# Token layer norms: adding channel tiles in pairs on GpSimd and VectorE ahead of TensorE's sums

### Which function is being tuned?

```python
def _ln_t(v, eps=1e-5):
    m = jnp.mean(v, axis=-1, keepdims=True)
    s = jnp.var(v, axis=-1, keepdims=True)
    return (v - m) / jnp.sqrt(s + eps)

# layer 0
x = x + conv_ssm(group_norm(x), ...)
# layer 1
t = _to_tokens(x)                                   # 8 x 1024 tokens x 512 channels
t = t + attention(_ln_t(t), qkv_w, qkv_b, proj_w, proj_b)     # 8 heads of 64
t = t + ffn(_ln_t(t), fc1_w, fc1_b, fc2_w, fc2_b)   # low Haar band -> 2048 hidden -> back
```

### Which lines change?

For each half of each norm, GpSimd adds T tiles 0 and 1 into an LSQ slot as soon as their residuals are in, and VectorE adds tiles 2 and 3 behind its residual additions; TensorE sums these two results for the mean. For the variance ScalarE writes four tiles of squares as before; GpSimd adds the squares of tiles 0 and 1, VectorE those of tiles 2 and 3 in its list just before the scaling, and TensorE sums the two results. In norm 1 the second half's add of squares stands behind the low band of the first half in VectorE's list. Three semaphores order it.

```diff
--- before.py
+++ after.py
@@ -354,6 +354,9 @@
         out_dve = signal("out_dve", 8)
         tn_pe = signal("tn_pe", 4)
         tn_sq = signal("tn_sq", 4)
+        pair_pool = signal("pair_pool", 4 * 2)
+        pair_dve = signal("pair_dve", 4)
+        squares_dve = signal("squares_dve", 4)
         tn_dve = signal("tn_dve", 4 * 8)
         tn_act = signal("tn_act", 4 * 6)
         v_pe = signal("v_pe", KT)
@@ -777,17 +780,19 @@
                             mm.then_inc(out_pe.sem, 1)
 
                     def token_means(which, i, cs):
+                        k = which * 2 + i
                         pe.wait_ge(*(out_dve, proj_dve)[which](4 * i + 4))
-                        for ct in range(CT):
-                            mm = pe.matmul(ps[:, 4 * i, :], ones_c[:], T[:, ct, cs], start=ct == 0, stop=ct == CT - 1)
-                        mm.then_inc(tn_pe.sem, 1)
+                        pe.wait_ge(*pair_pool(2 * k + 1))
+                        pe.matmul(ps[:, 4 * i, :], ones_c[:], LSQ[:, CT * i, :], start=True, stop=False)
+                        pe.wait_ge(*pair_dve(k + 1))
+                        pe.matmul(ps[:, 4 * i, :], ones_c[:], LSQ[:, CT * i + 1, :], start=False, stop=True).then_inc(tn_pe.sem, 1)
 
                     def token_variances(which, i):
                         k = which * 2 + i
-                        for ct in range(CT):
-                            pe.wait_ge(*tn_act(6 * k + ct + 1))
-                            mm = pe.matmul(ps[:, 4 * i + 1, :], ones_c[:], LSQ[:, CT * i + ct, :], start=ct == 0, stop=ct == CT - 1)
-                        mm.then_inc(tn_sq.sem, 1)
+                        pe.wait_ge(*pair_pool(2 * k + 2))
+                        pe.matmul(ps[:, 4 * i + 1, :], ones_c[:], LSQ[:, CT * i, :], start=True, stop=False)
+                        pe.wait_ge(*squares_dve(k + 1))
+                        pe.matmul(ps[:, 4 * i + 1, :], ones_c[:], LSQ[:, CT * i + 2, :], start=False, stop=True).then_inc(tn_sq.sem, 1)
 
                     def values(n):
 
@@ -1414,6 +1419,15 @@
                             nc.vector.scalar_tensor_tensor(out=T[:, ct, cs], in0=ps[:, 4 * i + ct, :], scalar=bias(ct), in1=T[:, ct, cs],
                                                            op0=ALU.add, op1=ALU.add).then_inc(done.sem, 1)
 
+                    def add_pair(which, i, cs):
+
+                        dve.wait_ge(*(out_dve, proj_dve)[which](4 * i + 4))
+                        nc.vector.tensor_tensor(LSQ[:, CT * i + 1, :], T[:, 2, cs], T[:, 3, cs], ALU.add).then_inc(pair_dve.sem, 1)
+
+                    def add_squares(which, i):
+                        dve.wait_ge(*tn_act(6 * (which * 2 + i) + 4))
+                        nc.vector.tensor_tensor(LSQ[:, CT * i + 2, :], LSQ[:, CT * i + 2, :], LSQ[:, CT * i + 3, :], ALU.add).then_inc(squares_dve.sem, 1)
+
                     def token_center(which, i, cs):
                         k = which * 2 + i
                         dve.wait_ge(*(out_dve, proj_dve)[which](4 * i + 4))
@@ -1436,10 +1450,14 @@
                     gate(second, second_cs)
                     dve.wait_ge(*x_in(32))
                     add_residual(first, first_cs, range(CT), *out_steps)
+                    add_pair(0, first, first_cs)
                     token_center(0, first, first_cs)
                     add_residual(second, second_cs, range(CT), *out_steps)
+                    add_pair(0, second, second_cs)
+                    add_squares(0, first)
                     token_scale(0, first, first_cs)
                     token_center(0, second, second_cs)
+                    add_squares(0, second)
                     token_scale(0, second, second_cs)
 
 
@@ -1508,9 +1526,12 @@
                             k_low_again(h + 2)
                     proj_steps = (proj_pe, lambda ct: o_b[:, ct:ct + 1], proj_dve)
                     add_residual(first, first_cs, range(CT), *proj_steps)
+                    add_pair(1, first, first_cs)
                     add_residual(second, second_cs, range(1), *proj_steps)
                     token_center(1, first, first_cs)
                     add_residual(second, second_cs, range(1, CT), *proj_steps)
+                    add_pair(1, second, second_cs)
+                    add_squares(1, first)
                     token_scale(1, first, first_cs)
 
                     def low_band(i, cs):
@@ -1525,6 +1546,7 @@
 
                     token_center(1, second, second_cs)
                     low_band(first, first_cs)
+                    add_squares(1, second)
                     token_scale(1, second, second_cs)
                     low_band(second, second_cs)
                     dve.wait_ge(*ll_dve(8))
@@ -1610,6 +1632,18 @@
                         if odd == 0 and 0 <= c < 4:
                             add_reverse(c)
 
+                    def add_pairs(which):
+
+                        for i, cs in CHUNKS:
+                            k = which * 2 + i
+                            pool.wait_ge(*(out_dve, proj_dve)[which](4 * i + 2))
+                            if which == 0 and i == 0:
+                                pool.wait_ge(*x_in(32))
+                            nc.gpsimd.tensor_tensor(LSQ[:, CT * i, :], T[:, 0, cs], T[:, 1, cs], ALU.add).then_inc(pair_pool.sem, 1)
+                            pool.wait_ge(*tn_act(6 * k + 2))
+                            nc.gpsimd.tensor_tensor(LSQ[:, CT * i, :], LSQ[:, CT * i, :], LSQ[:, CT * i + 1, :], ALU.add).then_inc(pair_pool.sem, 1)
+
+                    add_pairs(0)
                     for h in range(HEADS):
                         for kt in range(1, KT):
                             i = KT * h + kt
@@ -1620,6 +1654,7 @@
                                 pool.wait_ge(*den_pool(7 * h + kt - 1))
                             sums = DEN[:, h % 2, :]
                             nc.gpsimd.tensor_tensor(sums, PR[:, 0, :] if kt == 1 else sums, PR[:, i % 4, :], ALU.add).then_inc(den_pool.sem, 1)
+                    add_pairs(1)
```

### Where does the old version spend its time?

One profiled execution on the slowest core, in us unless ns is written; L12 is line 12 of the kernel. 1 busy time (PEld: TensorE's weight loads), 2 busy tenths in 40 slices (PEclk: granted clock), 3 DMA queues, 4 the chain that ended last, 5 costly groups with the idle time before them and its releaser, 6 DMA issues. The chain is left out here.

```text
span 6444.2 us, 51336 instructions
## 1 busy us (share of the span) xinstructions
PE 5621.0 (87%) x17632; PEld 2508.4 (39%) x17632; DVE 4505.9 (70%) x5738; ACT 2496.7 (39%) x3252; POOL 3072.8 (48%) x1460
## 2 busy tenths in 40 slices
PE   6879988799878998789988899878997789977899
PEld 3333443434334343343433444334443344433434
DVE  3985559865597665966569665696647967479574
ACT  2533335333353333533335333453424434244332
POOL 0863418544185442844338353383534825248352
PEclk9999999999999999999999999999999999999999
DMA  3420024100141002410024100240003400034001
GB/s 122 147 79 0 4 79 147 69 1 27 64 150 59 0 27 73 150 50 0 27 86 147 39 1 26 99 150 24 1 26 106 153 14 1 30 113 146 10 1 39
DMA packets 101755, 401.01 MB, mean 62 GB/s; under 512 B 11465, under 2 KB 12513, under 8 KB 96865
## 3 DMA queue, kind: packets, MB, share of 16 engines
q1 hardware_dynamic: 101440, 397.20, 17.7%
HBM read 379.16 MB, written 17.99 MB: 62 GB/s over the span
## 5 line engine op out<-in xcount | busy, mean ns | idle before, releaser
L1594 POOL TENSOR_TENSOR arena<-arena 128x1024 f32<-128x1024 f32 x512 | 1204.2, 2358 | 1605.9 <-DVE arena L1323 1468.0
L1622 POOL TENSOR_TENSOR arena<-arena 128x1024 f32<-128x1024 f32 x448 | 1078.9, 2408 | 1483.7 <-ACT arena L1238 1431.0
L1323 DVE TENSOR_TENSOR_SCAN arena<-arena,ps 128x512 f32<-128x512 f32 x1024 | 1279.5, 1250 | 0.2
L677 PE MATMUL ps<-arena,ident 128*128 128x512 f32 x2048 | 1004.4, 611 | 81.7 <-POOL arena L1594 81.7
L1057 ACT ACTIVATE arena<-arena,vecs 128x1024 f32<-128x1024 f32 x512 | 587.2, 1147 | 700.1 <-DVE arena L1323 662.4
L1466 DVE TENSOR_REDUCE maxima<-ps 128x1 f32<-128x1024 f32 x512 | 607.7, 1221 | 245.0 <-PE ps L841 240.4
L1238 ACT ACTIVATE arena<-ps 128x1024 f32<-128x1024 f32 x512 | 519.4, 1024 | 667.2 <-PE ps L864 649.3
L1303 DVE TENSOR_TENSOR ps<-arena,ps 128x512 f32<-128x512 f32 x1024 | 699.6, 684 | 34.3 <-PE ps L652 33.6
L652 PE MATMUL ps<-scans,sel 96*128 96x512 bf16 x1024 | 371.6, 393 | 331.5 <-DVE arena L1323 301.3
L862 PE MATMUL ps<-qk_parts 128*128 128x512 f32 x2048 | 623.1, 426 | 24.8 <-DVE arena L1479 14.8
L677 PEld LDWEIGHTS ps<-arena,ident 128*128 128x128 f32 x2048 | 387.0, 194 | 414.5 <-issue 269.8
(11 more groups left out here) (161 smaller groups left out, 7471.9 us busy)
## 6 DMA issues: line engine op xcount, KB each, us to landing
arena<-c_rows SPq DMA_DIRECT2D x552, 512.0 KB, 3.7
arena<-in_x SPq DMA_DIRECT2D x34, 1024.0 KB, 8.7
arena<-in_c SPq DMA_DIRECT2D x16, 1024.0 KB, 6.4
arena<-in_fc SPq DMA_DIRECT2D x8, 2048.0 KB, 13.4
out<-arena SPq DMA_DIRECT2D x32, 512.0 KB, 2.8
arena<-in_proj SPq DMA_DIRECT2D x9, 1024.0 KB, 4.8
arena<-in_fc SPq DMA_DIRECT2D x1, 4096.0 KB
wqkv<-in_qkv SPq DMA_DIRECT2D x1, 3072.0 KB
```

The lines of the kernel that those rows point to most:

```text
L677: mm = pe.matmul(out, ident[:], HC[:, u % 3, BANK * k:BANK * k + BANK], start=False, stop=n == N_STATE - 1)
L1323: ins = nc.vector.tensor_tensor_scan(h[:, cs][:, w], DECAY[:, u % 2, cs][:, w], ring(t)[:, w], start, ALU.mult, ALU.add)
L1594: ins = nc.gpsimd.tensor_tensor(HC[:, u % 3, :], H[:, u % 3, :], CB[:, j % 3, :], ALU.mult)
L1622: nc.gpsimd.tensor_tensor(sums, PR[:, 0, :] if kt == 1 else sums, PR[:, i % 4, :], ALU.add).then_inc(den_pool.sem, 1)
```

### How long did it take before?

| | |
|---|---|
| time, median of 3 runs | 6444.13 us (6443.85 to 6449.7) |
| the profiled execution, its own time | 6445.83 us |
| its span | 6444.2 us |
| TensorE matmul busy | 5621.0 us (87%) |
| VectorE busy | 4505.9 us (70%) |
| GpSimd busy | 3072.8 us (48%) |
| ScalarE busy | 2496.7 us (39%) |
| in 455 to 506 us (norm 0, first image): TensorE, VectorE, ScalarE, GpSimd busy | 43.61, 22.05, 11.06, 0.00 us of 51.00 |
| in 780 to 818 us (norm 1, first image): the same | 35.54, 18.09, 8.58, 0.00 us of 38.00 |

### Did it help?

The edit hardly moved the run time (-0.29%).

The changed kernel takes 6426.25 us (median of 7 runs, 6421.19 to 6432.09) against 6444.13 us before (median of 7 runs, 6441.93 to 6449.7). The ratio is 0.9971, with a 95% interval of 0.9959 to 0.9983: 18 us faster, clear of the noise but less than half of the 40 that were forecast. The profiled execution took 6425.61 us, its span is 6424.0 us against 6444.2.

The account below looks back on a forecast made before the run. At the token norms TensorE, working in program order, was taken as nearly the only engine at work; savings of 3.8 and 1.1 us made 4.9 us for each of eight images, some 40 us: 6404 us, likely 6393 to 6417.

Parts of the forecast that it names:

- Cost of a matmul, 0.87 us: At the token norms, a TensorE matmul of 512 f32 columns costs 0.87 us; two instead of four save 1.73 us a sum.
- First norm, 3.8 us an image: First half's variance sum ends 2.1 us earlier despite waiting for VectorE, next variances save 1.73 us: 3.8 us an image.
- GpSimd's add, 1.2 us, ready in time: In the first norm, GpSimd's half-width adds take about 1.2 us and are ready just before TensorE asks.
- Second norm, second half, 1.1 us saved: Sum of squares behind VectorE's low band ends at 811.75 us, last variance near 812.7 instead of 813.79: 1.1 us saved.
- The way it could be slower, a GpSimd add of 5 us: GpSimd add beside VectorE takes 5 us; each norm's last variance waits 3.5 us more: about 6455 us, slower at chance 0.03.
- The shift carries to the end: Nothing behind either norm waits for a transfer, so the 4.9 us an image, some 40 us, should carry to the end.

### Why was the prediction right in direction and twice too large?

**The main cause of the gain** is the first norm: there TensorE's sums of two instead of four tiles shorten the chain. With the pairs in the first norm alone the kernel took 6420.1 us against 6442.6 for the kernel before on the same chip, a ratio of 0.9966 (0.9954 to 0.9979), as much as the whole change (0.9971); in its trace 14.6 of 22.4 us lie in that norm and the attention behind it, the rest in parts that weren't changed. **The main cause of the missing gain** is the second norm, forecast at 1.1 us saved an image: with the pairs there alone the kernel was slower, 6453.46 us, a ratio of 1.0019 (1.0009 to 1.0029). There TensorE, idle for 5.37 instead of 1.71 us, ran the last variance sum at half its clock, and VectorE's adds slowed down beside GpSimd's.

**Cost of a matmul, 0.87 us.** Held where the clock was full. A mean sum takes 1.9 to 2.0 us from first start to end where it took 3.60 to 3.70.

**First norm, 3.8 us an image.** Right in its order of waits: TensorE stood 1.32 us until VectorE's sum of squares was there, and 2.17 us before the first value matmuls; the first image's attention projection started 3.45 us earlier. Over eight images the stretch from the out convolution to that projection fell by 24.4 us, not by 30.4. In three images TensorE's granted clock fell to 0.50 (1.2 instead of 2.4 GHz) behind those two new waits, and the first value tile took 5.40 instead of 3.70 us. The forecast took each wait at its own length and left out what the engine does after it. The stretch behind, attention, fell by 8.5 instead of 13.8 us, and in the same three images took 285.1 us where most others took 282.1. With filler matmuls, whose results nobody reads, in the two waits both stretches together fell by 11.0 us, and yet the total (6423.2 us) by only 3, which isn't clear of the noise; stretches that weren't edited took 9.4 us more in that trace. So what these falls cost in the total stays open.

**GpSimd's add, 1.2 us, ready in time.** The time was right (1.27 us), and no sum of the first norm waited for it. In the second norm's second half TensorE did wait for it: the first square was written about 0.6 us after ScalarE began at 803.89 us, and the first matmul began only at 806.52, once the second square was there and added, 2.0 us later. That wait didn't end the chain, as VectorE's sum of squares came later still (0.35 us of waiting at 808.94), but it lengthened TensorE's idle time.

**Second norm, second half, 1.1 us saved.** This step failed. The forecast moved VectorE's low band and the last variance sum forward at their old lengths. Timed from VectorE's first subtraction of the mean in that norm, its scaling of the second half was forecast at 23.79 + 1.73 - 1.1 = 24.4 us and came at 26.40, a miss of 2.0 us, 15 to 16 us over eight images, of the 22 that separate 6404 and 6426. Two mis-sized terms make up nearly all of these 2.0 us:

- *TensorE's clock, 0.95 us.* Before, the first of four matmuls started as soon as the first square was written, so TensorE stood idle for 1.71 us only. With pairs the mean sum in front is 1.7 us shorter, and the variance sum can't begin before two squares are written and added, 2.0 us more: 5.37 us of idle time. The granted clock then read 0.50 in a window where it had been 1.00, and a matmul took 2.07 us instead of 1.02. With five unread matmuls in the gap a matmul took 1.12 us, and the scaling came at 25.46 us; in three of eight images, where waits of 1.08 and 1.30 us remained, the clock fell all the same. The Trainium skill, TensorE: Matmul & The Clock Gate, "What's actually happening", says "the default state is throttled, and activity releases the throttle". The trace agrees: 0.50 behind the idle time, 1.00 in five of eight images once the filler matmuls stood there.
- *VectorE beside GpSimd, 0.76 us.* Two low-band adds, each of two SBUF tiles, took 2.05 us together instead of 1.29 while GpSimd added two SBUF tiles, and VectorE's sum of squares stood behind them. With the five matmuls kept and GpSimd's add taken out, the two took 1.28 or 1.29 us in all eight images, though the transfers ran no slower (437 GB/s, against 404 to 415 in the changed kernel), and the scaling came at 24.69 us. The Trainium skill, SBUF — State Buffer, "SBUF: two separate sides", says that a VectorE operation with two SBUF inputs and a GpSimd operation that reads SBUF take a shared pair of ports as an exclusive lock, and that the loser is blocked for the whole instruction. The trace fits, within the rough spans of GpSimd: its add ran from 805.19 to 806.46 us, and the two adds, begun at 805.57, ended at 807.62, where 1.29 us would have ended them at 806.86; one of the two took 1.45 us, the other its usual 0.68. The trace before could have told: an operation of VectorE on two SBUF tiles in attention took 0.69 us alone and 1.61 to 1.76 beside GpSimd's softmax sums.

About 0.3 us an image is left, which no run took apart. With both causes taken away the kernel took 6408.08 us. That it comes so near the 6404 forecast is partly luck: against the changed kernel's trace it gained 12.9 us in the second norm, but also 6.1 us in the scan part, which wasn't changed and where nothing had been forecast.

In the traces the second norm's second half misses the forecast by 15.1 us over eight images. The first norm and attention miss by another 11.3 us, and 7.6 us were gained behind the second norm, where the forecast had nothing.

**The way it could be slower, a GpSimd add of 5 us.** It didn't come about (1.27 us). Its own terms, two waits of 3.5 us less 4.9 us in each of eight images, add up to about 6461 us and not to 6455. The forecast looked for GpSimd's danger in its own duration; it lay in what its add did to VectorE beside it and in the idle TensorE.

**The shift carries to the end.** Roughly, and not for each part alone. The part from the last low band to the second feed-forward product even gained 5.1 us: the clock had fallen there in six of eight images before (27.86 against 26.18 us), and in three after.

### What carries over to other kernels?

Before taking work off TensorE, write down how long it will stand idle before the next matmul, and price those that follow at the half clock; here 3.7 us more of idle time cost 0.95 us an image, and with the slowed adds (0.76 us) that turned a forecast saving of 1.1 us into a loss of 0.9. Put adds of two SBUF tiles on GpSimd only where VectorE isn't adding two SBUF tiles at the same time and on the critical chain. Where a sum can start as soon as its first input is there, let it: waiting for a pair gives up the overlap that made the longer sum cheap.

### What did the runs show of the hardware?

The granted clock can fall behind short waits: in the kernel with five filler matmuls in norm 1 it was 0.50 after waits of 1.08 and 1.30 us, and the same waits left it at 1.00 in five other images. So one trace doesn't price a fall; count it over all images. Preventing falls at one place did not keep the time gained there: with fillers in norm 0, stretches that weren't edited took 9.4 us more. The scan part, untouched, differed by some us between kernels (2865.5 to 2874.1 us over seven images), and the start of the first out convolution by 5 us (459.62 to 464.82), so a total alone doesn't price a change of a few us. VectorE's adds of a PSUM tile kept their time beside GpSimd (0.75 us each in norm 0), while two adds of two SBUF tiles went from 1.29 to 2.05 us.
